# Four edits to the order of work in a four-layer mixture kernel: second weight load, first roundings, GpSimd's order, bias columns

### What is the reference?

```python
x = x + _L0_cond_ref(...)     # mixed low-rank weights
x = x + _L1_cond_ref(...)     # weights mixed by cond_8
# layer 2
w, sel = jax.lax.top_k(jax.nn.softmax(router_logits, axis=-1), 2)   # then normalised
out = sum over e of dense_w[:, e] * _gemma_mlp(x, gate[e], up[e], down[e])
out = out + _gemma_mlp(x, shared_gate, shared_up, shared_down)
# _gemma_mlp: (gelu(x @ gate) * (x @ up)) @ down
# layer 3
expert = jnp.argmax(opcode_onehot, axis=-1)
hidden = silu(x @ wu.T + bu) * (x @ wg.T + bg)
x = x + hidden @ wd.T + bd
```

### Which lines change?

Four edits to the order; no operation is added or dropped, and all sizes stay. In the load queue pair (1, 0) goes second, ahead of (0, 1), and pair (1, 1) ahead of the first layer-3 weights. ScalarE rounds the two parts of pair (1, 0) after the hidden roundings of steps 5 and 6 (before: parts of (1, 0) and (1, 1) from step 4 to 7) and pair (1, 1) between the two gelus of batch 0. GpSimd's list is put in that order. On VectorE the three operations of `bias_columns` are taken apart and put between shared steps 2 to 5, and `add_shared(1)` stands one step earlier.

```diff
--- before.py
+++ after.py
@@ -276,12 +276,11 @@
 
                 pick(0, 0)
                 load(0, 0)
-                pick(0, 1)
-                load(0, 1)
-                pick(1, 0)
-                load(1, 0)
+                for b, k in ((1, 0), (0, 1), (1, 1)):
+                    pick(b, k)
+                    load(b, k)
                 load_w3(0, picked[0, 0])
-                for b, k in ((1, 1), (2, 0), (2, 1), (3, 0)):
+                for b, k in ((2, 0), (2, 1), (3, 0)):
                     pick(b, k)
                     load(b, k)
                 pick(3, 1)
@@ -362,15 +361,14 @@
                     pool.tensor_tensor(hid_l[:, k % 3, :], hid[:, k % 2, :], hid_h[:, k % 3, :].bitcast(fp32),
                                        ALU.subtract).then_inc(hid_low, 1)
 
-                for k in range(4):
+                for k in range(5):
                     hidden_low_part(k)
                 wide_low_part(1, 0, 0)
-                hidden_low_part(4)
+                hidden_low_part(5)
                 wide_low_part(1, 0, 1)
-                hidden_low_part(5)
-                wide_low_part(1, 1, 0)
                 hidden_low_part(6)
                 hidden_low_part(7)
+                wide_low_part(1, 1, 0)
                 wide_low_part(1, 1, 1)
                 for b in TURNED[1:]:
                     for k in range(TOP_K):
@@ -472,10 +470,12 @@
                 for k in range(1, NSH):
                     gelu_step(k, k % 2, shg_ps[k % 3])
                     round_hidden(k - 1)
-                    if k >= 4:
-                        round_part(1, (k - 4) // 2, (k - 4) % 2)
+                    if k in (5, 6):
+                        round_part(1, 0, k - 5)
                 round_hidden(NSH - 1)
-                gelus(0)
+                gelu_step(NSH, 0, g_ps[0])
+                round_pair(1, 1)
+                gelu_step(NSH + 1, 1, g_ps[1])
                 round_batch(2)
                 gelus(1)
                 round_batch(3)
@@ -645,12 +645,17 @@
                     mark(dve.scalar_tensor_tensor(wsel[:, :].rearrange("p (b k) -> p b k", k=TOP_K), wnorm[:, :, :],
                                                   STOP_SCALE, wpart[:, :, :], ALU.mult, ALU.add))
 
+                def bias_pick():
+                    n = 2 * HC + 1
+                    mark(dve.tensor_tensor(bias_hot[:, :, :, :], bias_t.unsqueeze(2).broadcast_to([128, n, B, E]),
+                                           hot1[:, :, :].unsqueeze(1).broadcast_to([128, n, B, E]), ALU.mult))
+
                 def bias_columns():
-
-                    n = 2 * HC + 1
-                    then(dve.tensor_tensor(bias_hot[:, :, :, :], bias_t.unsqueeze(2).broadcast_to([128, n, B, E]),
-                                           hot1[:, :, :].unsqueeze(1).broadcast_to([128, n, B, E]), ALU.mult))
-                    then(dve.reduce_sum(bsel[:, :, :], bias_hot[:, :, :, :], axis=AX.X))
+                    settled()
+                    mark(dve.reduce_sum(bsel[:, :, :], bias_hot[:, :, :, :], axis=AX.X))
+
+                def bias_halves():
+                    settled()
                     dve.tensor_scalar(half_bias[:, :, :], bsel[:, 0:HC, :], 0.5, None, ALU.mult).then_inc(bias_ready, 1)
 
                 def hidden(k, n, weight=None):
@@ -749,10 +754,13 @@
                 first_share()
                 hidden(2, 0)
                 second_share()
+                bias_pick()
                 hidden(3, 1)
                 share_sum()
+                bias_columns()
                 hidden(4, 0)
                 share_scale()
+                bias_halves()
                 hidden(5, 1)
                 norm_shares()
                 hidden(6, 0)
@@ -763,11 +771,10 @@
                 expert_hidden(0, 0)
                 expert_hidden(0, 1)
                 add_shared(0)
+                add_shared(1)
                 expert_hidden(1, 0)
-                add_shared(1)
                 residual(0)
                 expert_hidden(1, 1)
-                bias_columns()
                 layer3(0)
                 expert_hidden(2, 0)
                 expert_hidden(2, 1)
```

### What did one profiled run look like?

How to read it: one execution, slowest core, us unless ns; L and a number is a source line. 1 busy time by engine, 2 the same in 40 slices (tenths; PEclk the granted TensorE clock), 3 DMA queues, 4 the chain that set the end, 5 groups by cost and what they waited for, 6 DMA issues and landing times.

```text
span 85.4 us, 1612 instructions
## 1 busy us (share of the span) xinstructions
PE 78.1 (91%) x500; PEld 68.4 (80%) x500; DVE 52.3 (61%) x116; ACT 47.1 (55%) x95; POOL 46.0 (54%) x44
## 2 busy tenths in 40 slices
PE   6999899999994889999947999999999999999990
PEld 6979788888862778896825897988986999999990
DVE  1599399884003454449969983959645944456271
ACT  6500996864069859507489695572292072059270
POOL 3020567589129999999998999992092000000000
PEclk9999999999999999999999999999999999999999
DMA  1996000789999999389977999989999988600102
GB/s 15 380 373 239 3 0 0 236 348 365 405 397 423 426 407 394 125 282 374 421 203 140 345 376 291 321 222 319 352 402 396 370 247 189 222 0 8 37 24 61
DMA packets 8791, 21.65 MB, mean 253 GB/s; under 512 B 976, under 2 KB 5200, under 8 KB 8784
## 3 DMA queue, kind: packets, MB, share of 16 engines
q1 hardware_dynamic: 8496, 20.77, 69.4%
q10 hardware_dynamic: 288, 0.79, 2.4%
HBM read 17.88 MB, written 0.52 MB: 216 GB/s over the span
## 4 chain that ended last, share of the span: by engine, by line
PE 43%; DMA 27%; POOL 7%; DVE 7%; SPq 6%; ACT 4%; issue 4%; DVEq 0%
PE bank L935 15%; DMA pair_w<-in_skill 9%; DMA b_mix<-p 8%; PE bank L908 7%; DMA shared_sb<-in_shared 6%; PE bank L950 5%; PE bank L918 4%; PE bank L965 3%; PE bank L919 3%; PE bank L921 3%; POOL pair_low L357 3%; SPq L255 3%; POOL hid_l L362 3%; DMA head_sb<-in_head 3%; SPq L240 2%
## 5 line engine op out<-in xcount | busy, mean ns | idle before, releaser
L357 POOL TENSOR_TENSOR pair_low<-pair_w,wide_h 128x512 fp32r<-128x512 f32 x16 | 20.5, 1307 | 7.5 <-ACT wide_h L451 7.3
L413 ACT ACTIVATE gelu<-bank 128x512 f32<-128x512 f32 x24 | 14.0, 593 | 9.2 <-PE bank L921 6.5
L667 DVE SCALAR_TENSOR_TENSOR hid<-gelu,wsel,bank 128x512 f32<-128x512 f32 x16 | 11.8, 736 | 6.8 <-PE bank L935 2.2
L451 ACT ACTIVATE wide_h<-pair_w 128x512 fp32r<-128x512 f32 x16 | 9.3, 622 | 6.5 <-DMA pair_w<-in_skill 6.4
L918 PE MATMUL bank<-wide_h,x_h 128*128 128x512 f32 x24 | 10.0, 418 | 1.8 <-DVE hid L667 1.8
L362 POOL TENSOR_TENSOR hid_l<-hid,hid_h 128x512 fp32r<-128x512 f32 x8 | 10.2, 1288 | 1.9 <-ACT hid_h L469 1.9
L665 DVE TENSOR_TENSOR hid<-gelu,bank 128x512 f32<-128x512 f32 x8 | 5.5, 687 | 8.7 <-ACT gelu L413 4.4
L681 DVE STREAM_TRANSPOSE p<-hid 128x512 f32<-128x512 f32 x12 | 8.5, 712 | 1.7 <-DMA b_mix<-p 1.4
L919 PE MATMUL bank<-wide_h,x_l 128*128 128x512 f32 x24 | 9.4, 390 | 0.0
L423 ACT ACTIVATE half<-bank,half_bias 128x128 f32<-128x128 f32 x12 | 3.7, 361 | 10.0 <-PE bank L950 7.1
L908 PE MATMUL bank<-x_t,pair_w 128*128 128x128 f32 x64 | 7.8, 278 | 0.7 <-DVE hid L665 0.7
(11 more groups left out here) (114 smaller groups left out, 157.1 us busy)
## 6 DMA issues: line engine op xcount, KB each, us to landing
pair_w<-in_skill SPq DMA_DIRECT2D x12, 768.0 KB, 8.0
w<-in_layer SPq DMA_DIRECT2D x6, 384.0 KB, 8.3
x_t<-p SPq DMA_DIRECT2D x12, 128.0 KB, 3.5
b_mix<-p SPq DMA_DIRECT2D x12, 128.0 KB, 4.0
shared_sb<-in_skill SPq DMA_DIRECT2D x1, 768.0 KB, 12.3
home_h<-in_skill SPq DMA_DIRECT2D x1, 768.0 KB, 4.6
home_l<-in_skill SPq DMA_DIRECT2D x1, 768.0 KB, 6.1
home_hid<-in_skill SPq DMA_DIRECT2D x1, 768.0 KB, 7.6
```

The costliest lines, as they stand in the source:

```text
L357: pool.tensor_tensor(low_of(b, k)[:, m, :], w[:, m, :], wide_h[:, ring_at(b, k) % RING, m, :].bitcast(fp32), ALU.subtract).then_inc(wide_l ...
L413: act.activation(gelu[:, n, :], ps[:, :], ACT.Gelu_apprx_tanh).then_inc(gelu_ready, 1)
L451: act.activation(wide_h[:, ring_at(b, k) % RING, m, :], w[:, m, :], ACT.Copy).then_inc(wide_high, 1)
L667: dve.scalar_tensor_tensor(hid[:, n, :], gelu[:, n, :], wsel[:, bass.DynSlice(weight, 1)], u_ps[n][:, :], ALU.mult, ALU.mult).then_inc(hid ...
```

### How fast was the old version?

| what | before |
|---|---|
| device time, median of 3 runs | 87.89 us (86.85 to 87.95) |
| profiled execution: its own time, its span | 86.78 us, 85.4 us |
| TensorE (PE) busy | 78.1 us, 91% |
| VectorE (DVE), ScalarE (ACT), GpSimd (POOL) busy | 52.3, 47.1, 46.0 us |
| GpSimd low part of one 128 x 512 tile (L357, L362) | 1307, 1288 ns |
| DMA rate in the 2.1 us slices from 14.9 us on | 236, 348, 365, 405, 397, 423, 426 GB/s |
| granted TensorE clock | 9 tenths or more in every slice |

### What was expected?

TensorE was taken to bound the kernel, busy 78.1 of 85.4 us, so removed idle time counts: 2.6 + 1.3 + 0.1 - 0.1 = 3.9 us, 87.9 to 84.0 us, range 82.8 to 86.0.

### Did it help?

New time over old: 0.9525, so faster.

The changed kernel takes 82.96 us (median of 4 executions, 82.69 to 83.34) against 87.37 us (86.62 to 87.95, one execution more than in the table before): ratio 0.9525, 95% interval 0.9422 to 0.9628. Run again on another occasion it took 82.76 us against 86.51, ratio 0.9576 (0.9511 to 0.9641). Ratios compare only executions within 1.5% of each kernel's fastest; where a kernel's executions spread wider, all four times are told. The profiled execution took 82.93 us, span 81.5 us (before: 86.78 and 85.4).

A forecast was written before the change was run, and what follows sets the result against it.

The forecast's parts named there:

- the first stretch: End of the shared tiles: 2.2 us of TensorE waits plus about 0.4 us of slower restarts go, 2.6 us.
- the bias columns: TensorE's 1.79 us wait for the hidden tile at 45.46 us: about 1.3 us comes back, then ScalarE's roundings limit.
- the earlier `add_shared(1)`: Moving add_shared one step earlier on VectorE was taken to be worth perhaps 0.1 us.
- contention: 0.1 us taken off; DMA gaps near 35 and 45 us were to absorb earlier loads and transposing transfers.
- the pair lands 2 us earlier: Load queue: pair (1, 0), second instead of third, lands near 22.3 us instead of 24.3.
- The strongest way to slower: Load lands no earlier, ScalarE waits later, 1.8 us of bias work delays hidden tiles 3 to 5: about 89.5 us.

### Why was the prediction right, and which of its terms were off?

**Outcome.** The forecast was 3.9 us less, 84.0 us from 87.9, with a range of 82.8 to 86.0; measured were 82.96 us, and 82.76 us on a second occasion (ratios 0.9525 and 0.9576). The main cause is the one it named: the stall at the end of the shared tiles, where ScalarE stood 4.09 us ahead of a rounding, with the gelu that TensorE's next products hang on behind it. With the load order changed alone, and nothing else, TensorE had no idle time between 12 and 37 us and the kernel took 84.33 us against 86.86 in the median; its two shortest executions, 83.02 and 83.73 us, give a ratio of 0.9605 (interval 0.9546 to 0.9663): most of the gain.

**The sum, and where it was luck.** The forecast added up 2.6 us for the first stretch, 1.3 for the bias columns, 0.1 for the earlier `add_shared(1)` and -0.1 for contention. In the two profiles the same places gave 3.3, 1.5 (with `add_shared(1)` in it, which was not measured alone) and -1.4 us, and 0.6 us came later, which no term named: 3.9 us again. That these agree to 0.1 us is luck, since the misses cancel. The time itself came out 1.0 us lower than forecast largely because the three executions of the kernel before that the forecast started from had a median of 87.89 us; its medians on other occasions are 86.51 to 86.91 us, and its profiled execution took 86.78.

**The step "the pair lands 2 us earlier".** Pair (1, 0), made the second load of the queue, was to land near 22.3 us. The mechanism held, the size was off: with the load order changed alone it landed at 21.1 us, 3.2 us earlier than 24.3. The forecast also took load order and rounding places together as one cure. They are two: with the roundings and GpSimd's order moved and the old load order, the pair still landed at 24.6 us and ScalarE waited 1.77 us, but TensorE's idle time between 12 and 37 us was 0.17 us. The time gained was not the same, though: the best executions took 85.33 and 85.81 us, against 83.02 and 83.73 with the load order alone, and TensorE later waited 1.34 us for the transposing transfer of batch 2. A wait at the head of an in-order list costs what stands behind it, so it is cured by an earlier arrival or by moving the waiter behind the urgent work.

**The term 2.6 us for the first stretch.** It was 3.3 us: the down product of shared step 5 started at 29.52 us instead of 32.71, from a like start of 24.90 and 24.82. TensorE's four idle times there (0.59, 0.85, 0.32 and 0.42 us) add up to 2.2 us, and the forecast put 0.4 us on the restarts behind them. A matmul of 512 columns issued behind another starts 0.23 us after it and lasts 0.39 us; one behind a wait starts after the whole 0.39 us and the idle time, and the next follows it 0.34 us later (26.02 and 26.36 us). That is some 0.27 us for each wait. At that rate, an estimate since two of the four stand ahead of matmuls of 128 columns, the four cost 1.1 us; with the 2.2 us of idle time it makes the 3.3.

**The term 1.3 us for the bias columns.** With the bias work out of the chain, the wait ahead of pair (3, 0) was to shrink until ScalarE's roundings set it. In the trace the mechanism held: the wait went from 1.79 to 0.80 us, which is 1.0 us, and TensorE was 1.5 us further ahead there, since a wait of 0.20 us ahead of layer 3 and its restart went too. ScalarE's roundings were the next limit, as forecast: they end at 38.4 us, and the layer-3 step on ScalarE stands right behind them.

**The term 0.1 us for contention.** The forecast let the DMA's gaps absorb the earlier loads and transposing transfers. This is the step that failed. TensorE, 4.7 us ahead at pair (3, 0), then waited 1.08 us for the transfer that transposes the hidden tile of batch 2, and was 3.3 us ahead behind it: 1.4 us given back. The profile before had the sign of it. There VectorE's transpose of batch 4 waited for the same transfer until the moment at which TensorE began to use it:

```profile
53.41 0.71 DVE L681 STREAM_TRANSPOSE p<-hid 128x512 f32<-128x512 f32 x1 [0.45 <-DMA b_mix<-p]
```

TensorE's down product started at 53.36 us: the slack was nil, and the forecast looked at the DMA's gaps near 35 and 45 us instead. The queue that issues the transfers shows it, first in the kernel before, then in the changed one:

```profile
44.90 0.97 SPq L246 DMA_DIRECT2D pair_w<-in_skill  x2
47.56 2.93 SPq L255 DMA_DIRECT2D b_mix<-p  x4
```

```profile
40.77 1.69 SPq L246 DMA_DIRECT2D pair_w<-in_skill  x2
42.86 2.67 SPq L255 DMA_DIRECT2D b_mix<-p  x4
```

The transfer was issued 4.7 us earlier, but only 0.4 us behind two weight loads of 768 KB, where 1.7 us lay between them before, and TensorE could use it only 3.3 us earlier. It follows the loads: from the issue of the first load to TensorE's start on the transfer it took 8.5 us in the kernel before, 9.3 in the changed kernel in both profiles, and 8.7 with the bias edit alone. The DMA share in 33 to 46 us, up from 0.80 to 0.98, can't be all of it: with the bias edit alone the DMA had its gaps as before (share 0.51 in 44 to 46 us, before 0.54). There the loads went out at 45.18 us (before 44.90), ahead of the wait that the edit shortens, so TensorE's gain didn't bring the transfer forward: its wait for the bias columns fell to 0.80 us, 1.69 us for the transfer stood behind, and the kernel took 86.55 us against 86.86 in the median (one execution of four, without a profile, took 84.94). That the loads' bytes hold the transfer up is argued from these times, and the distance to the loads isn't all of it: with the roundings moved alone it was 1.6 us, and TensorE waited 1.34 us.

The one change of order that was tried made it worse: with the two loads put ahead of the first transposing transfer, that of batch 1, the changed kernel took 87.23 us instead of 82.76, since TensorE then waited 3.60 us for that transfer and ran at a granted clock of 0.50 to 0.70 for 3.4 us behind it. The opposite, the transfer of batch 2 ahead of the two loads, was not run. Of what was given back, 0.6 us came in later, where in the kernel before TensorE's weight loads waited 0.33 us for a GpSimd low part and 0.32 us for a transposing transfer (at 64.6 and 65.7 us).

**What the forecast did not see: the bias edit's other effect.** Without the bias edit the otherwise changed kernel took 85.51, 87.95, 88.81 and 89.17 us, with it 82.22 to 83.34 us in eight executions. In the profile of 89.17 us the bias product on VectorE took 4.84 us instead of 0.48, from 38.37 to 43.21 us, while GpSimd ran low parts back to back until 42.86 us. In the other profiles it took 0.50 to 0.69 us at this place, and 0.47 to 0.48 us between the shared steps. So the edit takes it from a stretch in which GpSimd leaves no pause, and in which one profile of five caught the long block, to one with pauses. The Trainium skill, "SBUF — State Buffer", section "Who interferes with whom", says that a VectorE instruction with two SBUF inputs contends with a GpSimd instruction that reads SBUF, and that the one that starts first holds the shared ports for its whole instruction; this trace agrees that VectorE is held up, but not on the length: the product was held up not for one GpSimd instruction (1.3 us) but for four in a row. That the other long executions, and the two of 90.40 and 90.66 us with the roundings moved alone, have this cause wasn't seen: they have no profile. Their mean granted clock of 0.96 is that of the profiled one. All five come from the two kernels that have the moved roundings and the bias product in its old place; with the load order changed alone the four executions stayed between 83.02 and 85.23 us. So in these runs the moved roundings gained reliably only together with the bias edit. Why even the shortest execution without the bias edit, 85.51 us, is 2.2 us above the longest with it isn't known: it has no profile.

**The strongest way to slower** (the load doesn't land earlier and the bias work delays hidden tiles 3 to 5) did not occur: the load landed early, and the hidden tiles of steps 3 and 4 started only 0.3 and 0.1 us later (18.95 and 20.34 us on VectorE, before 18.64 and 20.24), that of step 5 3.6 us earlier (21.88, before 25.49).

### What carries over to other kernels?

When an in-order engine waits at the head of its list for data, ask first what urgent work stands behind it: moving the waiter cleared the stall as the earlier load did, and one of the two was enough for that. Then look at what comes later: in time the earlier load alone was worth some 2 us more here. Before you add up waits that will go, look for the transfer whose landing already coincides with its use further on, in the idle times of any engine that waits for it, and for the weight loads issued right ahead of it; it caps the sum. Where a VectorE operation with two SBUF inputs can stand elsewhere, keep it out of a stretch in which GpSimd runs back to back, the more so when TensorE hangs on it: one profile of five showed 4.84 us for 0.5 us of work.

### What did the runs show of the hardware?

- VectorE lost against GpSimd several times in a row: 4.84 us for an operation of 0.48 us. In the profile of the kernel before, where it got in after 0.69 us, the GpSimd instruction next to it took 1.55 us instead of 1.3. A smaller case is in the changed kernel: the 128 x 16 product at 22.48 us (L636) took 1.28 us, the length of the GpSimd instruction that had begun at 22.44 us; before it took 0.26 us.
- A gap on TensorE can cost more than itself. After the wait of 1.80 us with the load order changed alone the granted clock was 0.61 over 42.7 to 47.0 us; after the like wait of 1.79 us in the profile of the kernel before it was 1.00. So the same gap costs clock in some executions only. The changed kernel, with 0.80 us there, showed a mean clock of 1.00 in all eight executions. Time windows of the kernel with the load order changed alone, then of the kernel before:

```profile
36.00:42.70 6.70, 4.76 (x24) 3.44 (x22) 5.80 (x12) 5.09 (x11) 6.27 (x5) 1.00 0.92 347
42.70:47.00 4.30, 4.25 (x14) 3.53 (x15) 3.75 (x6) 2.16 (x5) 4.11 (x4) 0.61 0.95 287
```

```profile
36.00:45.40 9.40, 7.47 (x44) 5.98 (x42) 7.05 (x13) 5.42 (x12) 9.22 (x8) 1.00 0.87 296
45.40:50.00 4.60, 4.54 (x28) 4.03 (x28) 4.41 (x8) 3.81 (x8) 4.40 (x4) 1.00 0.97 293
```

- At the lower clock level, granted clock 0.50 or 1.2 GHz, matmuls of 512 columns took 0.63 us instead of 0.39: so in the stretch behind TensorE's 5.51 us of idle time, with VectorE's bias product blocked. The Trainium skill, "TensorE: Matmul & The Clock Gate", "Part 1: The HAM clock gate", has idleness lower the clock to half; the trace agrees.
